# A vision tower layer on one core: the head projections from stacked parts in one pass, the list products in one pass, fillers at the seams

## The chip, the core and the metric

One core of a Trainium2 chip runs the whole kernel. A core has TensorE (matrix products, into PSUM), VectorE, ScalarE, GpSimd and SyncE (here the issuer of most transfers), each with its own instruction stream; they wait for each other by semaphores. The metric is the device time of one execution in microseconds (us), and the number quoted is the median of several.

## What is computed

The input is 32 images of 64 x 256 x 4 values. Three layers follow each other:

```
h = tok(x)                                   # local token mixing: exp-weighted sums, gate, out projection, layer norm
h = concat([cls_tok, h], axis=1)             # 257 rows of 256 columns per image
h = h + attn(layernorm(h))                   # 16 heads of 16 columns
h = h + ffn(layernorm(h))                    # shared part and top 2 of 8 experts

holo_linear(x): resonance = x @ basis.T      # 32 harmonics
                return resonance @ (amp * cos(phase)).T    # 256 columns
q, k, v = holo_linear(x) with their own basis, amp, phase; the output of the heads goes through a fourth one
```

The head projections of the title are the second half of holo_linear: from 32 resonances to 256 columns, once each for q, k and v.

## The kernel before

The program has two stages with a barrier between them. **stage_a** does the token mixing and the attention for the 32 images (called batches), **stage_b** the feed-forward part with its routing.

Products are either plain float32, which TensorE's records show as two passes each, or float32r, which they show as one. A value that needs more than one float32r holds is split in a high part (a rounding copy) and a low part (the rest), and the product is made of high x high, low x high and high x low.

In stage_a each engine runs `steps_of(step)`: a step is one batch b, cut into 16 slots n (called steps 0 to 15 in the prediction, "step n"), and in each slot stands work of five batches: the scores and exponentials of b, the row maxima of b + 1 (from slot 13 on of b + 2), the projections of b + 2, the token mixing of b + 3, and the output of b - 1. The order within a slot is written out by hand, separately for each engine, and every engine follows its own list in order. What matters here:

- `turn` (slot 2) and `resonances` (slot 3) on TensorE make the 96 resonances (3 x 32) of batch b + 2 for 256 rows; ScalarE copies them to `rT`.
- `heads_qk` (slots 4 and 5) and `heads_v` (slot 11) multiply `rT` by `Wz`, whose 96 rows are zero except for the 32 rows of q, k or v; all three write the PSUM bank 6, one after the other. For q and k, `high` on ScalarE makes the high part and `low` on VectorE the low part, in the same slots; the bank is free for the next projection when `low` is done. `heads_qk` and `heads_v` are plain float32.
- SyncE's `spread_q` and `spread_k` put the parts of q and k into `q2` and `km` by transfers; `maxima` needs them from slot 13 on. SyncE's list for a step is: `spread_k` of b + 1 (second half), the two class transfers, `spread_q` of b + 2, the store of the result `h2` of b - 1, `spread_k` of b + 2 (first half), the load of x for b + 5, the two rows of maxima.
- `maxima` on TensorE writes two banks that VectorE's `maxima` reduces; each pair waits for the reduction of the pair before. `scores` of slot n wait for the exponentials of slot n - 1.
- `mixer_sum` (slots 4, 5), `mixer_inverse` (slot 5, two reciprocals on VectorE), `mixer_y` (slot 7, the gate, two VectorE instructions) and `mixer_out` (slots 8, 9; TensorE waits for `y_ok`) belong to the token mixing of b + 3.
- `attend_out` (slot 5) multiplies the stacked 96 rows `ro` (high, low, high of the output resonances) by `wos`: one pass in float32r over 96 rows. Its low part is VectorE's `out_low` in slot 4.

Ahead of the loop, W = amp x cos(phase) is built, spread into `Wz` and used for the class row; `filler` on TensorE are products that nobody reads.

In stage_b, `listed` multiplies one-hot tiles `hot_p` and `hot_q`, written by VectorE's `pick`, to put the row numbers of the tokens in the order of their experts; they are plain float32 products of 136 columns, spread over slots of the feed-forward loop. Their result is copied to the index table `itab`.

Of the kernel before, what the change touches and what calls it, by code (L numbers as in the profile page):

```python
# [23 lines left out]
D = C * H  # L24
# [22 lines left out]
ROUND = 12582912.0  # L47

# [20 lines left out]
def stage_a(nc, ctx, sem, a, hscr, mv3, rs3, eye, mhalf, ps):  # L69
# [10 lines left out]
    def temp(*shape):  # L80
# [32 lines left out]
    Wz = sb("Wz", [3 * HARM, 3, D])  # L113
# [31 lines left out]
    rT = sb("rT", [3 * HARM, NP])  # L145
# [15 lines left out]
    wo3 = temp(D)  # L161
    wos = sb("wos", [3 * HARM, D], F32R)
# [10 lines left out]
    ro = sb("ro", [3 * HARM, L], F32R)  # L173
# [3 lines left out]
    (c_load, c_set, d_step, half_ok, mask_ok, wb_ok, ew_ok, arg_ok, cos_ok, w_ok, clsvar_ok, clsrs_ok, clsz_ok, clsT_ps,  # L177
     clsT_ok, clsr_ps, clsr_ok, clsqkv_ps, spread_ok, mix_in) = (
        sem(x) for x in ("c_load", "c_set", "d_step", "half_ok", "mask_ok", "wb_ok", "ew_ok", "arg_ok", "cos_ok", "w_ok",
                         "clsvar_ok", "clsrs_ok", "clsz_ok", "clsT_ps", "clsT_ok", "clsr_ps", "clsr_ok", "clsqkv_ps",  # L180
# [9 lines left out]
    wo_in, vb_ok, vb_in, roh_ok = sem("wo_in"), sem("vb_ok"), sem("vb_in"), sem("roh_ok")  # L190
    r_ps, r_ok, qk_ps, v_ps, v_ok, hi_ok, lo_ok = (
# [74 lines left out]
    def _(sp):  # L266
# [18 lines left out]
        for k in range(3):  # L285
            sp.dma_start(wo3[k * HARM:(k + 1) * HARM, :], W[3 * HARM:P, :]).then_inc(wo_in, 16)
# [28 lines left out]
        def step(b, p):  # L315
# [7 lines left out]
            if has(b + 2):  # L323
                spread_q(b + 2, p + 2)
# [3 lines left out]
            if has(b + 2):  # L328
                spread_k(b + 2, p + 2, 0)
# [21 lines left out]
    def _(pe):  # L351
# [71 lines left out]
        def heads_qk(j, n):  # L423

            if n == 0:
                pe.wait_ge(r_ok, j + 1)
            else:
                pe.wait_ge(lo_ok, 2 * j + 1)
            for f in range(FT):
                last = pe.matmul(ps[:, 6, f * L:(f + 1) * L], Wz[:, n, f * P:(f + 1) * P], rT[:, 0:L], start=True, stop=True)  # L430
            last.then_inc(qk_ps, 1)

        def heads_v(m):

            pe.wait_ge(lo_ok, 2 * m + 2)
            for t in range(LT):
                last = pe.matmul(ps[:, 6, t * D:(t + 1) * D], rT[:, t * P:(t + 1) * P], Wz[:, 2, :], start=True, stop=True)
            last.then_inc(v_ps, 1)

        def cls_tiles(m, p, n):  # L440

            if n == 0 and m == 0:
                pe.wait_ge(spread_ok, 1)
# [90 lines left out]
        def step(b, p):  # L534
            for n in range(NH):
# [63 lines left out]
        pe.wait_ge(clsz_ok, 1)  # L599
        for f in range(FT):  # L600
            last = pe.matmul(ps[:, 6, f:f + 1], clsz[:, f * P:(f + 1) * P], one1[:], start=True, stop=True)
        last.then_inc(clsT_ps, 1)
# [3 lines left out]
        last.then_inc(clsr_ps, 1)  # L606
        pe.wait_ge(clsr_ok, 2)
        pe.wait_ge(w_ok, 1)
        for n in range(2):
            for f in range(FT):  # L610
                pe.matmul(ps[:, 4, n * FT + f:n * FT + f + 1], Wz[:, n, f * P:(f + 1) * P], rT[:, CLS:N], start=True,
                          stop=True)
        pe.matmul(ps[0:NH, 7, 0:D], rbc[:], Wz[:, 2, :], start=True,
                  stop=True).then_inc(clsqkv_ps, 1)
        filler(5, 12)
        steps_of(step, -2, -2)
        pe.wait_ge(spread_ok, 3)
# [7 lines left out]
        last.then_inc(ot_ps, 1)  # L625
        pe.wait_ge(on_ok, LT * B + 1)
        for f in range(FT):
            last = pe.transpose(ps[:, 5, f * B:(f + 1) * B], on[0:B, 0, f * P:(f + 1) * P], eye[0:B, 0:B])
        last.then_inc(onT_ps, 1)
        pe.wait_ge(onT_ok, B + 1)  # L630
# [5 lines left out]
        pe.matmul(ps[:, 7, 0:D], ro[:, 0:P], wos[:], start=True, stop=True).then_inc(o_ps, 1)  # L636


    @block.scalar
    def _(act):  # L640
# [56 lines left out]
        def step(b, p):  # L697
            for n in range(NH):
# [11 lines left out]
                if has(b + 2):  # L710
# [14 lines left out]
                if has(b - 1):  # L725
# [3 lines left out]
                    if n == 4:  # L729
                        act.wait_ge(ro_ps, b)  # L730
                        act.activation(ro[:], ps[0:3 * HARM, 7, 0:L], ACT.Copy).then_inc(roh_ok, 1)
# [19 lines left out]
        act.wait_ge(clsT_ps, 1)  # L751
        act.activation(zT[:, :, CLS:N], ps[:, 6, 0:FT].rearrange("p (f o) -> p f o", o=1), ACT.Copy).then_inc(clsT_ok, 1)
        act.wait_ge(clsr_ps, 1)
        act.activation(rT[:, CLS:NP], ps[0:3 * HARM, 5, 16:17].broadcast_to([3 * HARM, 2]), ACT.Copy).then_inc(clsr_ok, 1)
# [7 lines left out]
        act.activation(ro[:, 0:B], ps[0:3 * HARM, 6, 0:B], ACT.Copy).then_inc(roh_ok, 1)  # L762
# [3 lines left out]
    def _(dve):  # L766
# [33 lines left out]
        def attn_stats(b, p):  # L800
# [8 lines left out]
            dve.tensor_scalar(rs2[:], mv2[:, :, 1], EPS, None, ALU.add).then_inc(ln2, 1)  # L809

# [59 lines left out]
        def step(b, p):  # L870
            for n in range(NH):
# [9 lines left out]
                if has(b + 2) and n == 4:  # L881
                    low(b + 2, p + 2, 0)
                if has(b - 1) and n == 4:
                    out_low(b - 1)
                if n == 5:
                    if has(b + 3):
                        mixer_inverse(b + 3, 0)
                    if has(b + 2):
                        low(b + 2, p + 2, 1)
                    if has(b - 1):  # L890
                        residual(b - 1, p - 1)
                    if has(b + 3):
                        mixer_inverse(b + 3, 1)
                if has(b + 3) and n == 7:
# [26 lines left out]
        dve.memset(Wz[:], 0.0)  # L921
        for t in negr:
# [20 lines left out]
        dve.tensor_scalar(clsrs[:], clsmv[:, 1:2], EPS, None, ALU.add).then_inc(clsvar_ok, 1)  # L943
# [9 lines left out]
        dve.tensor_scalar(clsz[:], clsr[:], clsmv[:, 0:1], clsrs[:], ALU.subtract, ALU.mult).then_inc(clsz_ok, 1)  # L953
# [20 lines left out]
        dve.tensor_copy(rbc[:], rT[:, CLS:N].broadcast_to([3 * HARM, NH])).then_inc(clsr_ok, 1)  # L974
        attn_stats(0, 0)
        dve.wait_ge(clsqkv_ps, 1)
# [21 lines left out]
        dve.wait_ge(wo_in, 16 * 3)  # L998
        chain(dve.tensor_copy(wos[:], wo3[0:3 * HARM, :]))
        dve.tensor_tensor(wos[2 * HARM:3 * HARM, :], wo3[2 * HARM:3 * HARM, :], wos[2 * HARM:3 * HARM, :],  # L1000
# [1092 lines left out]
```

## Time and profile before

| | |
|---|---|
| median of 3 runs | 2326.11 us (2321.05 to 2334.31) |
| profiled execution | 2322.05 us |
| its span, first to last instruction | 2320.2 us |
| mean granted TensorE clock over the span | 0.982 |
| busy: TensorE / VectorE / ScalarE / GpSimd | 2135.5 / 1413.9 / 1006.7 / 687.9 us |
| transfers: moved, HBM read, HBM written | 189.24 MB, 84.32 MB, 49.58 MB |

The profile is that of one execution. Times are us from the start of the span. A matmul's record covers its whole way through the array, so that records of neighbours overlap, and a high busy share is no proof that TensorE is at its peak. Idle time of an engine that nobody waits for costs nothing. The granted clock has two levels, 1.00 for 2.4 GHz and 0.50 for 1.2 GHz; a value between them is a stretch with both. Stage_a ends near 1276 us, stage_b begins near 1278 us.

### The profile page before, as it was taken

The page shows a single profiled execution, that of the slowest core. Times are in us where ns is not written, and L with a number is a line of the kernel's source. Part 1 is how long each engine was busy: PE and PEld are TensorE (multiplying, and loading weights), DVE is VectorE, ACT ScalarE, POOL GpSimd, SP SyncE. Part 2 cuts the span into 40 slices and gives each one's busy share as a digit, 9 for nine tenths or more (in the row PEclk, how much of TensorE's full clock was granted, in tenths as well). Part 3 has the DMA queues.
Part 4 walks back from the last instruction along what each step waited for, and adds up shares of the span by engine and source line. Part 5 has one row for each costly group of instructions (what it writes and reads, how often), then busy time and mean ns, then how long its engine had stood idle before and what let it go on. Part 6 is the DMA issues. An engine that isn't in the chain of part 4 may idle for free. (4 is left out here: it accounts for less than half of the span.)

```text
span 2320.2 us, 42607 instructions
## 1 busy us (share of the span) xinstructions
PE 2135.5 (92%) x15706; PEld 1856.2 (80%) x15706; DVE 1413.9 (61%) x3029; ACT 1006.7 (43%) x2076; POOL 687.9 (30%) x737
## 2 busy tenths in 40 slices
PE   5899999989999998999986899989999999999998
PEld 4677777767777777777764899989999888889998
DVE  7566666666666666766653454477664444444776
ACT  2145454554545455454544333322223555554332
POOL 4324232332323233232210211100002333333766
PEclk9799999999999999999998899999999999999999
DMA  2423424243342323224230533200002333333665
GB/s 78 74 50 74 72 56 77 51 83 57 70 77 51 78 55 80 64 64 77 42 66 18 190 119 129 77 28 29 28 19 80 103 104 104 105 106 102 185 184 157
DMA packets 125273, 189.24 MB, mean 82 GB/s; under 512 B 23153, under 2 KB 76418, under 8 KB 125074
## 3 DMA queue, kind: packets, MB, share of 16 engines
q1 hardware_dynamic: 101232, 134.65, 24.7%
q0 software_dynamic: 12736, 34.69, 5.2%
q10 hardware_dynamic: 11106, 17.19, 2.3%
q8 instruction: 133, 2.18, 0.4%
q14 instruction: 66, 0.54, 0.1%
HBM read 84.32 MB, written 49.58 MB: 58 GB/s over the span
## 5 line engine op out<-in xcount | busy, mean ns | idle before, releaser
L835 DVE TENSOR_REDUCE mx<-ps 128x2 f32<-128x514 f32 x512 | 350.9, 685 | 184.3 <-PE ps L467 184.3
L665 ACT ACTIVATE pT<-ps 128x514 f32<-128x514 f32 x512 | 306.7, 601 | 356.2 <-PE ps L484 351.4
L467 PE MATMUL ps<-km,q 112*128 112x258 f32 x1024 | 262.8, 338 | 102.4 <-DVE mx L835 90.4
L467 PEld LDWEIGHTS ps<-km,q 112*128 112x128 f32 x1024 | 162.4, 191 | 200.6 <-DVE mx L835 141.8
L1974 POOL DMA_INDIRECT z<-zd,itab x136 | 129.2, 950 | 484.4 <-DVE itab L1887 268.4
L484 PE MATMUL ps<-q,km 114*128 114x258 f32 x1024 | 227.5, 305 | 3.1 <-ACT pT L665 3.1
L1271 PE MATMUL ps<-zhi,whi 128*128 128x256 f32 x1056 | 217.8, 288 | 4.0 <-DVE wlo L1914 3.9
L1271 PE MATMUL ps<-zhi,wlo 128*128 128x256 f32 x1056 | 213.9, 284 | 0.0
L1271 PE MATMUL ps<-zlo,whi 128*128 128x256 f32 x1056 | 213.5, 284 | 0.0
L1299 ACT ACTIVATE sil<-ps 128x512 f32<-128x512 f32 x132 | 79.0, 598 | 280.4 <-PE ps L1271 280.4
L484 PEld LDWEIGHTS ps<-q,km 114*128 114x128 f32 x1024 | 161.2, 192 | 45.6 <-ACT pT L665 35.4
L1081 POOL TENSOR_TENSOR rs<-rs,mhalf 128x2 f32<-128x2 f32 x32 | 22.3, 696 | 518.7 <-DVE mv L867 518.7
L1271 PEld LDWEIGHTS ps<-zhi,whi 128*128 128x128 f32 x1056 | 164.2, 191 | 4.5 <-issue 4.5
L1271 PEld LDWEIGHTS ps<-zlo,whi 128*128 128x128 f32 x1056 | 164.6, 190 | 0.0
L1271 PEld LDWEIGHTS ps<-zhi,wlo 128*128 128x128 f32 x1056 | 164.2, 191 | 0.0
L1333 DVE TENSOR_TENSOR uu<-ps,sil 128x512 f32<-128x512 f32 x132 | 91.1, 690 | 112.4 <-ACT sil L1299 111.7
L1441 DVE TENSOR_TENSOR hlo<-ps,hhi 128x256 fp32r<-128x256 f32 x136 | 57.8, 425 | 164.5 <-ACT hhi L1419 164.5
L1993 POOL DMA_INDIRECT raws<-yd,idxs x130 | 131.2, 1010 | 82.7 <-PE ps L1271 41.6
L1339 DVE TENSOR_TENSOR hlo<-uu,hhi 128x512 fp32r<-128x512 f32 x132 | 96.7, 732 | 92.1 <-ACT hhi L1308 92.1
L1308 ACT ACTIVATE hhi<-uu 128x512 fp32r<-128x512 f32 x132 | 83.4, 632 | 146.7 <-DVE uu L1333 141.6
L501 PE MATMUL ps<-pT,va 128*32 128x257 f32 x2048 | 142.0, 390 | 0.0
L776 DVE RECIPROCAL rden<-ps 128x256 f32<-128x256 f32 x64 | 112.0, 1752 | 27.2 <-PE ps L389 27.2
(318 smaller groups left out, 4983.9 us busy)
## 6 DMA issues: line engine op xcount, KB each, us to landing
yd<-raws SPq DMA_DIRECT2D x136, 128.0 KB, 1.8
q<-qhi SPq DMA_DIRECT2D x128, 129.0 KB, 4.2
km<-khi SPq DMA_DIRECT2D x256, 64.5 KB, 3.2
xs<-in_x SPq DMA_DIRECT2D x64, 256.0 KB, 4.4
z<-hscr SPq DMA_DIRECT2D x46, 256.0 KB, 2.9
raws<-in_wu SPq DMA_DIRECT2D x12, 768.0 KB, 4.7
hscr<-h SPq DMA_DIRECT2D x34, 256.0 KB, 5.1
zd<-z SPq DMA_DIRECT2D x33, 256.0 KB, 2.0
```

Of the source, the lines that this page charges most:

```text
L467: last = pe.matmul(ps[:, k, 0:NP], q2[p % U][0:MAXROW, QAT[g], t * P:(t + 1) * P], km[p % 2][0:MAXROW, k, g, :], start=True, stop=True)
L484: pe.matmul(ps[:, score_bank(b, n // 2) + k, 0:NP], km[p % 2][0:MAXROW + 2, k, g, t * P:(t + 1) * P], q2[p % U][0:MAXROW + 2, QAT[g], :], ...
L501: last = pe.matmul(ps[SLOT * j:SLOT * (j + 1), 7, 0:N], va[p % 2][:, t, h, :], pT[:, h, t, :], start=False, stop=(t == LT - 1), skip_group ...
L665: act.activation(pT[:, 2 * g:2 * g + 2, t, :], ps[:, score_bank(b, n):score_bank(b, n) + 2, 0:N], ACT.Exp, scale=HD ** -0.5).then_inc(s_ok, 1)
L776: dve.reciprocal(rden[:, f, :], ps[:, 3, f * L:(f + 1) * L]).then_inc(y_step, 1)
L835: dve.tensor_reduce(mx[:, t, 2 * QAT[g]:2 * QAT[g] + 2], ps[:, 0:2, 0:N], AX_X, ALU.max, negate=True).then_inc(mx_ok, 1)
L1271: last = pe.matmul(ps[:, 2 * (u % 2) + c, m * L:(m + 1) * L], w_[:, u, at:at + P], z_[:, f, :], start=(n == 0), stop=(n == len(mm) - 1))
L1308: act.activation(hhi[:, u % 2, :], uu[:, u % 2, :], ACT.Copy).then_inc(hhi_ok, 1)
L1333: dve.tensor_tensor(uu[:, u % 2, :].rearrange("p (c l) -> p c l", c=2), ps[:, 2 * (u % 2):2 * (u % 2) + 2, L:2 * L], sil[:, u % 2, :].rear ...
L1339: dve.tensor_tensor(hlo[:, u % 2, :], uu[:, u % 2, :], hhi[:, u % 2, :], ALU.subtract).then_inc(hlo_ok, 1)
L1974: pool.indirect_dma_start(zg(i), None, zd_rows, bass.IndirectOffsetOnAxis(itab[:, i:i + 1], 0)).then_inc(zg_in[i % NG], 16)
L1993: pool.indirect_dma_start(yg[q][0:rows, (t * TOP + n) * D:(t * TOP + n + 1) * D], None, yd, bass.IndirectOffsetOnAxis(idxs[0:rows, c * LT ...
```

## The change

- The resonances of a batch are split: ScalarE's copy becomes the high part `rhi`, and VectorE makes the rest `rlo` (`res_low`, slot 4). SyncE's new `spread_r` issues nine transfers of 32 rows by 1 KB that stack high, rest and high of q, k and v in `rst`, one plane for each; TensorE waits for all nine (`r_in`). The weights are stacked likewise in `wst` (high, high, low), in float32r, and `heads_qk` and `heads_v` multiply the 96 stacked rows, filled up with zero rows to 128, in one pass.
- `heads_qk`, `high` and `low` move from slots 4 and 5 to 6 and 7 on TensorE, ScalarE and VectorE. On VectorE `low` for k now stands in slot 7 ahead of `mixer_y`. On SyncE `spread_r` stands where `spread_q` stood, and `spread_q` behind the store of `h2`.
- `wos` and `ro` also get zero rows up to 128.
- Ahead of the loop, 12 transfers instead of 3 copy W; VectorE builds `wst` and `wos` from the copies, ahead of the class row's work. The class row keeps plain float32 with `Wz` and gets its own small `rcls`. Some semaphores are merged.
- `hot_p` and `hot_q` become float32r, and `listed` single-pass products; row numbers are centred on 4096 before, and put back in the copy to `itab`.
- Fillers are added on TensorE in the last two steps and behind them, and in stage_b around the first `turn`.

```diff
+    wst = sb("wst", [P, 3, D], F32R)
-    rT = sb("rT", [3 * HARM, NP])
+    rhi = sb("rhi", [3 * HARM, L], F32R)
+    rlo = sb("rlo", [3 * HARM, L], F32R)
+    rst = sb("rst", [P, 3, L], F32R)
@@ SyncE
-        for k in range(3):
-            sp.dma_start(wo3[k * HARM:(k + 1) * HARM, :], W[3 * HARM:P, :]).then_inc(wo_in, 16)
+        for n in range(4):
+            for k in range(3):
+                sp.dma_start(w4[k * HARM:(k + 1) * HARM, n, :], W[n * HARM:(n + 1) * HARM, :]).then_inc(wo_in, 16)
...
+        def spread_r(j):
+
+            sp.wait_ge(rl_ok, j + 1)
+            if later(j):
+                sp.wait_ge(v_ps, j)
+            for place, part in enumerate((rhi, rlo, rhi)):
+                for n in range(3):
+                    sp.dma_start(rst[place * HARM:(place + 1) * HARM, n, :].bitcast(F32),
+                                 part[n * HARM:(n + 1) * HARM, :].bitcast(F32)).then_inc(r_in, 16)
...
             if has(b + 2):
-                spread_q(b + 2, p + 2)
+                spread_r(b + 2)
             if has(b - 1):
                 sp.wait_ge(h2_ok, b)
                 sp.dma_start(hscr[bass.ds(b - 1, 1)].rearrange("n p t d -> p (n t) d"), h2[:]).then_inc(h2_out, 16)
             if has(b + 2):
+                spread_q(b + 2, p + 2)
                 spread_k(b + 2, p + 2, 0)
@@ TensorE
         def heads_qk(j, n):
             if n == 0:
-                pe.wait_ge(r_ok, j + 1)
+                if j == 0:
+                    pe.wait_ge(spread_ok, 1)
+                pe.wait_ge(r_in, 16 * 9 * (j + 1))
             else:
                 pe.wait_ge(lo_ok, 2 * j + 1)
             for f in range(FT):
-                last = pe.matmul(ps[:, 6, f * L:(f + 1) * L], Wz[:, n, f * P:(f + 1) * P], rT[:, 0:L], start=True, stop=True)
+                last = pe.matmul(ps[:, 6, f * L:(f + 1) * L], wst[:, n, f * P:(f + 1) * P], rst[:, n, :], start=True, stop=True)
...
+                    if b == B - 1 and n > 0:
+                        filler(0, 1)
...
-                    if n in (4, 5):
-                        heads_qk(b + 2, n - 4)
+                    if n in (6, 7):
+                        heads_qk(b + 2, n - 6)
...
+                        if b == B:
+                            filler(0, 4)
...
+                    if n in (3, 4) and b == B:
+                        filler(0, 4)
@@ ScalarE
-                        act.activation(rT[:, 0:L], ps[0:3 * HARM, 6, 0:L], ACT.Copy).then_inc(r_ok, 1)
-                    if n in (4, 5):
-                        high(b + 2, p + 2, n - 4)
+                        if later(b + 2):
+                            act.wait_ge(r_in, 16 * 9 * (b + 2))
+                        act.activation(rhi[:], ps[0:3 * HARM, 6, 0:L], ACT.Copy).then_inc(r_ok, 1)
+                    if n in (6, 7):
+                        high(b + 2, p + 2, n - 6)
@@ VectorE
+        def res_low(j):
+            dve.wait_ge(r_ok, j + 1)
+            dve.tensor_tensor(rlo[:], ps[0:3 * HARM, 6, 0:L], rhi[:], ALU.subtract).then_inc(rl_ok, 1)
...
                 if has(b + 2) and n == 4:
-                    low(b + 2, p + 2, 0)
+                    res_low(b + 2)
                 if has(b - 1) and n == 4:
                     out_low(b - 1)
                 if n == 5:
                     if has(b + 3):
                         mixer_inverse(b + 3, 0)
-                    if has(b + 2):
-                        low(b + 2, p + 2, 1)
                     if has(b - 1):
                         residual(b - 1, p - 1)
                     if has(b + 3):
                         mixer_inverse(b + 3, 1)
+                if has(b + 2) and n in (6, 7):
+                    low(b + 2, p + 2, n - 6)
                 if has(b + 3) and n == 7:
                     mixer_y(b + 3)
...
+        dve.wait_ge(wo_in, 16 * 12)
+        plain = lambda t: t.rearrange("p (j k d) -> p k d j", j=HALF, k=2)
+        turned = lambda t: t.rearrange("p (k d j) -> p k d j", k=2, j=HALF)
+        for n in range(2):
+            for f in range(FT):
+                dve.tensor_copy(turned(wst[0:3 * HARM, n, f * P:(f + 1) * P]), plain(w4[:, n, f * P:(f + 1) * P]))
+        dve.tensor_copy(wst[0:3 * HARM, 2, :], w4[:, 2, :])
+        chain(dve.tensor_copy(wos[0:3 * HARM, :], w4[:, 3, :]))
...
@@ stage_b
+    hots = nc.alloc_sbuf_tensor_at("hots", [P, 2 * PICK * (P + NQ)], F32R, offset=raws_at + 4 * WIDE)
+    hot_p = [hots[:, n * PICK * P:(n + 1) * PICK * P] for n in range(2)]
+    hot_q = [hots[:, 2 * PICK * P + n * PICK * NQ:2 * PICK * P + (n + 1) * PICK * NQ] for n in range(2)]
...
+            pe.wait_ge(rt_step, 1)
+            filler(24)
             turn(pe, 0)
+            filler(24)
```

## Rows read from the trace of the kernel before

**Rows 1.** Table by stretches: length, busy us of each engine, granted clock, transfers.

```profile
600.00:636.80 36.80, 33.40 (x244) 26.64 (x244) 24.95 (x54) 18.54 (x37) 11.79 (x14) 1.00 0.37 67
1200.00:1202.00 2.00, 1.22 (x6) 1.01 (x5) 0.87 (x2) 0.00 (x0) 0.00 (x0) 0.59 1.07 145
1582.00:1753.00 171.00, 171.00 (x1447) 171.00 (x1447) 111.49 (x256) 43.82 (x73) 0.00 (x0) 1.00 0.08 26
```

**Rows 2.** Timeline of TensorE in one batch: start, us, line, tiles, count, idle before.

```profile
604.05 0.51 PE L467 MATMUL ps<-km,q 112*128 112x258 f32 x2
...
607.22 1.03 PE L430 MATMUL ps<-rT,Wz 96*128 96x256 f32 x4
...
608.33 1.89 PE L389 MATMUL ps<-ewT,ekv 128*128 128x256 f32 x8
...
610.53 0.28 PE L496 MATMUL ps<-pcs,vbds 128*128 128x258 f32 x1
...
613.84 0.39 PE L397 MATMUL ps<-browr,oner 128*128 128x256 f32 x1 [0.37 <-DVE rden L786]
...
618.15 0.58 PE L467 MATMUL ps<-km,q 112*128 112x258 f32 x2
...
620.41 1.03 PE L437 MATMUL ps<-Wz,rT 96*128 96x256 f32 x4
...
621.75 0.49 PE L451 MATMUL ps<-khi,bdh 128*128 128x258 f32 x2
...
622.80 0.47 PE L467 MATMUL ps<-km,q 112*128 112x258 f32 x2
```

**Rows 3.** Timeline of VectorE in the same batch.

```profile
604.59 0.69 DVE L835 TENSOR_REDUCE mx<-ps 128x2 f32<-128x514 f32 x1 [0.60 <-PE ps L467]
605.20 0.68 DVE L818 TENSOR_TENSOR qlo<-ps,qhi 128x512 fp32r<-128x512 f32 x1
605.91 0.42 DVE L813 TENSOR_TENSOR ro<-ps,ro 32x256 fp32r<-32x256 f32 x1
...
610.18 1.75 DVE L776 RECIPROCAL rden<-ps 128x256 f32<-128x256 f32 x1
...
613.10 0.69 DVE L786 SCALAR_TENSOR_TENSOR rden<-tq,rden 128x512 f32<-128x512 f32 x1
```

**Rows 4.** Timeline of ScalarE in the same batch.

```profile
608.29 0.60 ACT L658 ACTIVATE khi<-ps 128x512 fp32r<-128x512 f32 x1 [0.27 <-PE ps L430]
...
620.61 0.60 ACT L665 ACTIVATE pT<-ps 128x514 f32<-128x514 f32 x1
```

**Rows 5.** Groups of TensorE by line and shape: busy us, mean ns, idle before.

```profile
L1579 PE MATMUL ps<-raws 128*128 128x136 f32 x260 | 35.5, 279 | 0.0
...
L530 PE MATMUL ps<-wos,ro 96*128 96x256 f32 x64 | 18.8, 376 | 2.3 <-DVE ro L813 2.3
```

**Rows 6.** Timeline of SyncE's issues, at the start and in the batch.

```profile
37.01 1.87 SPq L286 DMA_DIRECT2D pT<-W  x3
...
609.69 2.52 SPq L300 DMA_DIRECT2D q<-qhi  x4
```

**Rows 7.** Transfers by line: issues, KB each, median us from issue to landing.

```profile
km<-khi SPq DMA_DIRECT2D x256, 64.5 KB, 3.2
...
pT<-W SPq DMA_DIRECT2D x3, 32.0 KB, 1.9
```

**Rows 8.** Timeline of TensorE behind longer waits, early and late in stage_a.

```profile
63.88 0.58 PE L397 MATMUL ps<-browr,oner 128*128 128x256 f32 x1 [3.40 <-DVE rden L786]
...
1200.99 0.80 PE L467 MATMUL ps<-km,q 112*128 112x258 f32 x2 [0.79 <-DVE mx L835]
...
1207.22 0.49 PE L451 MATMUL ps<-khi,bdh 128*128 128x258 f32 x2
```

**Rows 9.** Chain that ended last, first products of stage_b: start, us, line, count.

```profile
1286.93 5.46 PE ps L1271 x24
...
1294.26 2.88 PE ps L1271 x24
```

More of the change, by code:

```diff
@@ L47 @@
 ROUND = 12582912.0
+CENTRE = 4096.0
 def build(nc, a, out):
@@ L436, in heads_v @@
             for t in range(LT):
-                last = pe.matmul(ps[:, 6, t * D:(t + 1) * D], rT[:, t * P:(t + 1) * P], Wz[:, 2, :], start=True, stop=True)
+                last = pe.matmul(ps[:, 6, t * D:(t + 1) * D], rst[:, 2, t * P:(t + 1) * P], wst[:, 2, :], start=True,
+                                 stop=True)
             last.then_inc(v_ps, 1)
@@ L598, in _ @@
         pe.wait_ge(c_set, 1)
-        pe.wait_ge(clsz_ok, 1)
+        pe.wait_ge(clsn_ok, 2)
         for f in range(FT):
             last = pe.matmul(ps[:, 6, f:f + 1], clsz[:, f * P:(f + 1) * P], one1[:], start=True, stop=True)
-        last.then_inc(clsT_ps, 1)
+        last.then_inc(cls_ps, 1)
         pe.wait_ge(clsT_ok, 1)
@@ L605, in _ @@
             last = pe.matmul(ps[0:3 * HARM, 5, 16:17], basT[:, f, :], zT[:, f, CLS:N], start=(f == 0), stop=(f == FT - 1))
-        last.then_inc(clsr_ps, 1)
+        last.then_inc(cls_ps, 1)
         pe.wait_ge(clsr_ok, 2)
@@ L610, in _ @@
             for f in range(FT):
-                pe.matmul(ps[:, 4, n * FT + f:n * FT + f + 1], Wz[:, n, f * P:(f + 1) * P], rT[:, CLS:N], start=True,
+                pe.matmul(ps[:, 4, n * FT + f:n * FT + f + 1], Wz[:, n, f * P:(f + 1) * P], rcls[:, 0:1], start=True,
                           stop=True)
         pe.matmul(ps[0:NH, 7, 0:D], rbc[:], Wz[:, 2, :], start=True,
-                  stop=True).then_inc(clsqkv_ps, 1)
+                  stop=True).then_inc(cls_ps, 1)
         filler(5, 12)
         steps_of(step, -2, -2)
-        pe.wait_ge(spread_ok, 3)
+        pe.wait_ge(spread_ok, 4)
         pe.wait_ge(ones_in, 16 * 2 * 2)
@@ L921, in _ @@
         dve.memset(Wz[:], 0.0)
+        dve.memset(wst[3 * HARM:P, :, :].bitcast(F32), 0.0)
+        dve.memset(wos[3 * HARM:P, :].bitcast(F32), 0.0)
+        dve.memset(rst[3 * HARM:P, :, :].bitcast(F32), 0.0)
+        dve.memset(ro[3 * HARM:P, :].bitcast(F32), 0.0)
         for t in negr:
@@ L973, in _ @@
         dve.wait_ge(clsr_ok, 1)
-        dve.tensor_copy(rbc[:], rT[:, CLS:N].broadcast_to([3 * HARM, NH])).then_inc(clsr_ok, 1)
+        dve.tensor_copy(rbc[:], rcls[:, 0:1].broadcast_to([3 * HARM, NH])).then_inc(clsr_ok, 1)
         attn_stats(0, 0)
-        dve.wait_ge(clsqkv_ps, 1)
+        dve.wait_ge(wo_in, 16 * 12)
[6 more added lines that the diff above has]
+        chain(dve.tensor_copy(wos[0:3 * HARM, :], w4[:, 3, :]))
+        rows = slice(2 * HARM, 3 * HARM)
+        for n in range(2):
+            for f in range(FT):
+                dve.tensor_tensor(turned(wst[rows, n, f * P:(f + 1) * P]), plain(w4[rows, n, f * P:(f + 1) * P]),
+                                  turned(wst[rows, n, f * P:(f + 1) * P]), ALU.subtract)
+        dve.tensor_tensor(wst[rows, 2, :], w4[rows, 2, :], wst[rows, 2, :], ALU.subtract).then_inc(spread_ok, 1)
+        dve.wait_ge(cls_ps, 3)
         chain(dve.tensor_copy(clsh[:], ps[:, 4, 0:2 * FT].rearrange("p (n f) -> p n f", n=2)))
@@ L1180, in stage_b @@
     spot_p, spot_q = (raws[:, n * T * TOP:(n + 1) * T * TOP] for n in range(2))
-    hot_p = [raws[:, WIDE + n * PICK * P:WIDE + (n + 1) * PICK * P] for n in range(2)]
-    hot_q = [raws[:, WIDE + 2 * PICK * P + n * PICK * NQ:WIDE + 2 * PICK * P + (n + 1) * PICK * NQ] for n in range(2)]
+    hots = nc.alloc_sbuf_tensor_at("hots", [P, 2 * PICK * (P + NQ)], F32R, offset=raws_at + 4 * WIDE)
+    hot_p = [hots[:, n * PICK * P:(n + 1) * PICK * P] for n in range(2)]
+    hot_q = [hots[:, 2 * PICK * P + n * PICK * NQ:2 * PICK * P + (n + 1) * PICK * NQ] for n in range(2)]
     gates = sb("gates", [P, T, TOP])
@@ L1591, in places, with filler @@
                 pe.matmul(ps[:, 6, NE:2 * NE], ones[:], mask[:, BANK:WIDE], start=True, stop=True).then_inc(pos_ps, 1)
+            def filler(count):
+                for i in range(count):
+                    pe.matmul(ps[:, 2, 0:P], ones[:], ones[:], start=True, stop=True)
+            pe.wait_ge(rt_step, 1)
+            filler(24)
             turn(pe, 0)
+            filler(24)
             for k in range(XN):
@@ L2073, in layout @@
     row = row[:, :B * LT + 1]
-    o["codes"] = f(row.astype(np.float32))
+    o["codes"] = f(row.astype(np.float32) - CENTRE)
     o["rowid"] = f(np.arange(P, dtype=np.float32)[:, None])
```

45 lines of the change are left out of this document (25 added, 20 removed).

## The prediction

> **What bounds the kernel now.** Three views are read, in this order. First the table by stretches: a batch of the first stage takes 36.8 us, of which TensorE is busy 33.40 and VectorE 24.95, and the stretch in the second stage where the lists are made has TensorE busy in all of its 171 us [rows 1]. So TensorE's instructions count at their full price in the second stage, but in the first 3.4 us of each batch are waits, and the timelines must say where. The second view is TensorE's timeline of one batch, the third those of VectorE and ScalarE [rows 2 to 4]. In them the reader is to see which engine releases each step around the head projections. All times below are on this batch's clock.
>
> The query projection at step 4 lies between two pairs of maxima. The second pair starts at 604.05 and VectorE reduces it from 604.59, right after the one before: the projection fills a wait that the maxima impose. The key projection at step 5 is real cost: it starts at 607.22 and the second sum at 608.33. The value projection at step 11 starts at 620.41, while ScalarE's exponentials run from 620.61 for 0.60, and the next scores need them: it too fills a wait [rows 2 to 4].
>
> The sum is made against the profiled execution, 2322.05 us with a span of 2320.2; the median of the runs is 2326.11, so 4 us (0.2%) lie between them, inside the runs' own spread of 13.
>
> **Head projections, TensorE's side.** Two matmuls of 256 columns in two passes each become two in one pass. The row for a 96-row single pass says 376 ns a piece, the one for 128 rows 0.28 us at 610.53 [rows 5, 2]; I read the 0.10 us between them as a second walk over the columns, and with the rows filled up take 0.11 us between starts, an estimate. Of the three projections and the output projection only what stands at step 5 shortens the path: the key projection leaves, the output projection takes its start and half its time, and the second sum begins at 607.45 and not 608.33, 0.88 us sooner. Step 4 and step 11 gain nothing, since maxima and exponentials set their ends.
>
> **Head projections, the new wait.** At step 4 VectorE subtracts (0.42 us, as the output part's subtraction of the same width) where it now makes the query's low part, 605.20, so the rests are there at 605.62 [rows 3]. SP then issues nine transfers. Its own rows give 0.62 to 0.63 us for each, whatever they carry [rows 6]; the ninth starts at 605.65 + 8 x 0.62 = 610.6. Transfers of the same form (32 rows of 1 KB) land 1.9 us after their issue [rows 7], so TensorE may start at 612.5. It reaches its new place, after the scores of step 6, at 610.53 - 0.88 = 609.65. It waits 2.85 us, and behind this wait stand the values, the scores of step 7 and all that ScalarE and VectorE make of them. Bounds: 3.2 us to land, as the key transfers' row has it, adds 1.3; rows of VectorE that overlap by some hundredths may take 0.2 off. No row shows an issue much under 0.6, and below that the new wait can't shrink.
>
> The Trainium skill, DMA: Bandwidth & Descriptors, section Rules for kernel authors, speaks against this part: many small transfers should be joined, as under 64 KB one pays mostly overhead; the nine carry 32 KB each. Its section Latency and other measured facts gives about 0.6 us to the first byte; were that the landing, the sum below would be 30 x 1.3 = 39 us less (an estimate from that page). The trace's 1.9 decides.
>
> **Head projections, what is late next.** From 612.6: the query's two passes end at 613.0; ScalarE's high part takes 0.60 [rows 4], 613.7; VectorE's low part 0.68 [rows 3], 614.45; the keys start at 614.5. ScalarE has the exponentials of step 7 in front of the keys' high part, so that ends at 615.9, and the low part at 616.6. Only behind it does VectorE, in its new order, multiply the gate: two instructions of 0.69, until 618.0. TensorE's first output sum of the mixer waits for that; it starts at 618.05, where it now starts at 613.84, the gate being ready at 613.79 [rows 2, 3]. **That is 4.2 us later per batch.** Even with transfers that take no time the order alone costs 2 us: query at 609.7, its low part not before the reciprocal that starts at 610.18 (0.65 sooner) and the step's maximum are through, 612.5, keys' low part 614.4, gate 615.8.
>
> Behind step 8 the batch runs as before, its gaps being waits for maxima and exponentials that move along. On SP the key and query transfers start at 616.6 and not 609.69 [rows 6]: twelve issues, the last at 623.45, landed at 626.65 by 3.2 us. The first maxima that need them stand at 622.80 now and at 627.0 then: hidden, by 0.35. If not, up to 1 us more. SP's issues rise from 25 to 34 a batch, 21 us of 41: the transfer of the last result is queued behind the nine, the query's behind that result, and neither has a reader near. ScalarE's new wait for the last batch's transfers is long met.
>
> So 30 full batches x 4.2 = 126 us, 120 to 165 with the bounds.
>
> **The clock.** Each batch then has TensorE idle for 2.85 us and, 3 us on, for 2.4. The trace has such places: after 3.40 us without work the mixer's output at 63.88 starts at double durations, and late in the stage, where several waits follow each other, the last of 0.79 us, the granted clock is 0.59 at 1200 to 1202, that is 2.4 GHz for a part and 1.2 for the rest [rows 8, 1]. The same instructions, from the maxima of step 10 to the class products of step 12, then took 1207.22 - 1200.99 = 6.23 us against 621.75 - 618.15 = 3.60: 2.6 us for a fall [rows 8, 2]. Nothing shows how often the new waits would bring one; between none and all 30 batches (0 to 78 us) I take 17, 44 us, rather more than half, since each of the two new waits is three times that last one.
>
> **Start.** Twelve transfers at 0.62 take SP from 37.0 to 44.5 [rows 6], behind VectorE's work there. Then eleven VectorE instructions of at most 0.42 stand ahead of the class rows, partly hidden. The first batch's projections have little beside them, so that nearly all of 8 x 0.62 + 1.9 = 6.9 us stands bare: the gate that TensorE waited for until 63.88 [rows 8] comes about 6 us later. The second batch: 4. Memsets: 1. Together 11 us, 6 to 16.
>
> **Lists.** 260 records become 130, so the group's 35.5 us halve [rows 5] in a stretch where TensorE never rests [rows 1]; as a record's 279 ns overlap their neighbours', I take 15 us saved. VectorE's instructions keep their number and have 171 - 111 = 60 us to spare there. Bounds: 18 by the halved busy time, 0 if both passes stay.
>
> **Fillers.** The first 24 projections of the second stage take 5.46 us where the next take 2.88 [rows 9]; kept warm they gain 2.6, and the last result's chain before some 2; the fillers inside the last two steps may cost as much as 2. I take 4, between 0 and 6. Centring the list values, the moved buffers and fewer semaphores cost nothing on any busy engine.
>
> **Sum:** 2322 + 126 + 44 + 11 - 15 - 4 = 2484, told as 2485. Its own range: 2322 + 120 + 0 + 6 - 18 - 6 = 2424 to 2322 + 165 + 78 + 16 = 2581.
>
> **The rivals.** First, transfers hidden, order not: if SP's nine overlap each other and the clock holds, each batch loses 2 us: 2322 + 60 + 5 - 19 = 2368. For it: the landing row, 1.9 us, is short. Against it: SP's rows, one after another without a gap. Second, on the other side, faster: the nine are there before 609.65 and the gate doesn't wait for the keys. Then step 5's 0.88 us counts, 28 us over 32 batches, and the sum is 2322 - 28 - 19 = 2275. It decides at 609.65 for the transfers, which needs issues of some 0.25 us, and at 613.79 for the gate; the rows have 0.62 and 618. Third, the two sides cancel at about 0.4 us a batch: 2322. That the zero rows don't bring the single pass to full rate is a rival to the matmul's price only: 0.2 us in each projection, inside the wait.
>
> **How the numbers follow.** Forecast 0.66; order only, 2368: 0.14; faster, 2275: 0.15; within 0.5%: 0.05. A measurement of this kernel can tell about 0.5% from no change. So slower 0.80, same 0.05, faster 0.15. The range takes the forecast's own, less the corner where every bound falls high at once, down to the first rival: 2360 to 2565.
>
> **What would show it.** Right: TensorE idle in each batch before the query projection, released by a transfer of the stacked parts, 2 to 4 us; a second wait for the gate at step 8; a batch of 41 to 44 us; granted clock under 1.00 in the first stage; list records halved at the same spacing. Wrong: nine issues in under 3 us, or a gate ready before 614; a clock of 1.00 throughout takes the 44 us back alone.

## The result and the profile after

The changed kernel takes **2576.67 us** (median of four runs, 2572.55 to 2577.67) against 2324.1 us of the kernel before beside it: a ratio of **1.1075**, 95% interval 1.1038 to 1.1112. That is slower, as forecast, but by 253 us where 159 were forecast, and outside the range by 12 us. The profiled execution has a span of 2575.9 us, 255.7 more than before.

Where these 255.7 us lie is read from ScalarE's rounding of the resonances (`rhi`, before `rT`), which stands once in each batch. Between two of them lay 36.8 us in most batches before; now the mean of 30 batches is 45.08 (from 97.86 to 1450.33 us), and before it was 36.58 over 30: 30 x 8.5 = 255 us. The batch ahead of those is 7.6 us longer, the first rounding 0.3 later, the way from the last one to the second stage's first products 5.6 longer, and the rest of the second stage 13.1 shorter. The sum is 255.7.

One batch, by stretches of TensorE (columns as in [rows 1]: length, busy time of PE, PEld, DVE, ACT, POOL, granted clock, transfers). Here the rounding stands at 587.97. The batch is one of the shorter ones, with 43.41 us to the next rounding:

```profile
588.00:600.40 12.40, 8.30 (x49) 7.28 (x49) 8.14 (x11) 3.29 (x7) 0.00 (x0) 1.00 0.10 25
600.40:605.00 4.60, 4.48 (x27) 2.70 (x27) 0.69 (x1) 2.04 (x4) 0.00 (x0) 0.63 0.16 58
605.00:607.10 2.10, 0.10 (x1) 0.00 (x0) 2.00 (x4) 0.64 (x2) 0.00 (x0) 1.00 0.02 7
607.10:611.00 3.90, 3.66 (x13) 3.00 (x13) 2.32 (x9) 0.17 (x1) 0.69 (x1) 0.56 1.01 155
...
616.30:631.30 15.00, 13.47 (x112) 10.57 (x109) 9.62 (x23) 10.28 (x21) 10.15 (x11) 1.00 0.22 58
```

Two stretches run at a granted clock of 0.63 and 0.56, a mixture of 2.4 GHz and 1.2; in the one-us slices from 601 to 604 and from 608 to 610 it is 0.50. Each stands right behind a wait. Not every batch is like this one: in ten of the thirty the clock falls behind the first wait and is still at 0.50 when TensorE stands idle in the second. The next batch is one of them; there it stays at 0.50 until past 658, its gate being at 649.83:

```profile
648.00:649.00 1.00, 0.09 (x1) 0.00 (x0) 1.00 (x2) 0.60 (x1) 0.00 (x0) 0.50 0.00 0
649.00:650.00 1.00, 0.17 (x1) 0.17 (x2) 0.96 (x3) 0.00 (x0) 0.00 (x0) 0.50 0.19 66
```

TensorE's timeline of the first of these two batches shows the waits and what the clock does to like instructions:

```profile
597.38 0.40 PE L505 MATMUL ps<-q,km 114*128 114x258 f32 x2
600.48 0.60 PE L450 MATMUL ps<-rst,wst 128*128 128x256 f32 x2 [2.70 <-DMA rst<-rhi]
...
601.22 1.96 PE L522 MATMUL ps<-pT,va 128*32 128x257 f32 x16
...
607.13 0.39 PE L415 MATMUL ps<-browr,oner 128*128 128x256 f32 x1 [2.03 <-DVE rden L818]
...
607.88 2.05 PE L420 MATMUL ps<-outw,rden 128*128 128x256 f32 x4
...
611.99 1.11 PE L420 MATMUL ps<-outw,rden 128*128 128x256 f32 x4
...
613.63 1.09 PE L522 MATMUL ps<-pT,va 128*32 128x257 f32 x16
...
616.34 0.49 PE L472 MATMUL ps<-khi,bdh 128*128 128x258 f32 x2
...
617.39 0.47 PE L488 MATMUL ps<-km,q 112*128 112x258 f32 x2
```

The values take 1.96 us behind the first wait and 1.09 later, the output sums 2.05 and 1.11. SyncE's issues and VectorE's instructions ahead of the two waits:

```profile
593.59 1.77 SPq L318 DMA_DIRECT2D rst<-rhi  x3
595.41 1.86 SPq L318 DMA_DIRECT2D rst<-rlo  x3
597.30 1.86 SPq L318 DMA_DIRECT2D rst<-rhi  x3
```

```profile
593.15 0.41 DVE L845 TENSOR_TENSOR rlo<-ps,rhi 96x256 fp32r<-96x256 f32 x1
...
601.74 0.69 DVE L854 TENSOR_TENSOR qlo<-ps,qhi 128x512 fp32r<-128x512 f32 x1 [1.92 <-ACT qhi L688]
605.07 0.69 DVE L854 TENSOR_TENSOR klo<-ps,khi 128x512 fp32r<-128x512 f32 x1 [2.63 <-ACT khi L688]
605.67 0.68 DVE L815 SCALAR_TENSOR_TENSOR tq<-tq,ps 128x512 f32<-128x512 f32 x1
606.39 0.69 DVE L818 SCALAR_TENSOR_TENSOR rden<-tq,rden 128x512 f32<-128x512 f32 x1
```

The chain of the prediction stands there link by link: rests, nine issues of some 0.6 us, landing, query, low part, key, low part, gate. TensorE's waits between 110 and 1300 us (total, times, longest) have the same two at their head, behind the maxima's, which were there before:

```profile
PE ps L488 <- DVE mx L871: 85.2, 132, 1.0
PE ps L450 <- DMA rst<-rhi: 74.4, 27, 3.8
PE ps L415 <- DVE rden L818: 50.5, 27, 2.0
```

The gains are there too. The list products have one record where there were two, and the output projection takes 288 ns where it took 376 (lines by shape, against [rows 5]); the experiments below show that the zero rows have little part in this. The first 24 products of the second stage take 4.60 us in the chain that ended last, against 5.46 [rows 9]:

```profile
L1634 PE MATMUL ps<-hots 128*128 128x136 f32 x130 | 18.3, 263 | 0.0
...
L551 PE MATMUL ps<-wos,ro 128*128 128x256 f32 x64 | 13.3, 288 | 1.8 <-DVE ro L849 1.8
```

```profile
1555.69 4.60 PE ps L1326 x24
...
1562.04 3.03 PE ps L1326 x24
```

### The profile page after: what moved, and what is told of

Its sections match the earlier page's. It is cut to its first block and busy times, and to the rows that moved or that the text cites. A ratio compares the mean times of both kernels' runs of the same rounds, so it can differ in the third digit from the quotient of the medians.

```text
span 2575.9 us, 42573 instructions
## 1 busy us (share of the span) xinstructions
PE 2236.1 (87%) x15486; PEld 1925.2 (75%) x15486; DVE 1430.6 (56%) x3075; ACT 1002.6 (39%) x2076; POOL 685.7 (27%) x737
## 5 line engine op out<-in xcount | busy, mean ns | idle before, releaser
L488 PE MATMUL ps<-km,q 112*128 112x258 f32 x1024 | 296.7, 376 | 121.4 <-DVE mx L871 107.3
L488 PEld LDWEIGHTS ps<-km,q 112*128 112x128 f32 x1024 | 191.0, 221 | 218.4 <-DVE mx L871 147.2
L505 PE MATMUL ps<-q,km 114*128 114x258 f32 x1024 | 253.0, 333 | 15.7 <-ACT pT L695 15.6
L505 PEld LDWEIGHTS ps<-q,km 114*128 114x128 f32 x1024 | 183.8, 218 | 69.9 <-issue 36.3
L522 PE MATMUL ps<-pT,va 128*32 128x257 f32 x2048 | 168.0, 448 | 0.0
```

Source lines behind the costliest of these rows:

```text
L488: last = pe.matmul(ps[:, k, 0:NP], q2[p % U][0:MAXROW, QAT[g], t * P:(t + 1) * P], km[p % 2][0:MAXROW, k, g, :], start=True, stop=True)
L505: pe.matmul(ps[:, score_bank(b, n // 2) + k, 0:NP], km[p % 2][0:MAXROW + 2, k, g, t * P:(t + 1) * P], q2[p % U][0:MAXROW + 2, QAT[g], :], ...
L522: last = pe.matmul(ps[SLOT * j:SLOT * (j + 1), 7, 0:N], va[p % 2][:, t, h, :], pT[:, h, t, :], start=False, stop=(t == LT - 1), skip_group ...
```

## The experiments

The theory: each batch is late for three reasons that can be told apart, the wait for nine transfers, the new order at the gate, and TensorE's clock falling behind both waits. The rival: the falls cost little, and the order does it all. All runs are read by one table. It cuts a batch at four events of the timelines, the rounding, TensorE's first output sum (L415, the gate), the first class product (L472), the first product of the maxima behind it (L488, which needs the query's and the key's transfers), and the next rounding; means over the 30 full batches (31 in the kernel before and in the moved one), in us. Each ratio is to the kernel before as timed beside that run.

| kernel | rounding to gate | gate to class products | class to maxima | maxima to rounding | batch | time, ratio to before |
|---|---|---|---|---|---|---|
| before | 13.63 | 7.81 | 1.09 | 14.09 | 36.62 | 2324 |
| changed | 18.80 | 11.12 | 1.12 | 14.04 | 45.08 | 2576.67, 1.1075 |
| e1_warm | 18.03 | 7.82 | 2.67 | 14.87 | 43.38 | 2529.74, 1.0884 (1.0861 to 1.0906) |
| e2_three | 15.61 | 10.51 | 1.17 | 14.01 | 41.30 | 2456.49, 1.0564 (1.0538 to 1.0589) |
| e3_yfirst | 17.01 | 9.50 | 3.12 | 14.97 | 44.60 | 2568.83, 1.1054 (1.1033 to 1.1075) |
| e5_moved | 16.19 | 10.42 | 1.29 | 14.13 | 42.02 | 2486.97, 1.0700 (1.0678 to 1.0722) |
| e7_warm_early | 18.08 | 7.82 | 1.10 | 14.02 | 41.03 | 2459.89, 1.0582 (1.0560 to 1.0604) |
| e8_hifirst | 15.61 | 10.14 | 1.28 | 14.05 | 41.08 | 2456.68, 1.0566 (1.0542 to 1.0590) |
| e9_all | 13.69 | 8.52 | 2.26 | 14.46 | 38.93 | 2384.76, 1.0255 (1.0233 to 1.0278) |
| e10_hifirst_warm | 15.61 | 7.83 | 2.73 | 14.60 | 40.77 | 2450.87, 1.0556 (1.0518 to 1.0594) |

**Work in both waits (e1_warm).**

```diff
+                    if n == 6:
+                        pe.wait_ge(rl_ok, b + 3)
+                        filler(6, 11)
                     if n in (6, 7):
                         heads_qk(b + 2, n - 6)
...
+                    if n == 8:
+                        pe.wait_ge(y_step, 3 * (b + 3) + 2)
+                        filler(3, 9)
```

> The changed kernel with two added stretches of products that nobody reads: eleven of 512 columns ahead of the query projection (TensorE starts them when the low part of the resonances stands, so that they fall into the wait for the nine transfers) and nine ahead of the mixer's output. What is waited for stays as it is. Theory (the clock's falls are the larger half of the loss): the changed kernel's batch is 45.1 us against 36.6; 5.3 us of the 8.5 are the later gate, part of that already at the slow clock. With the falls gone the granted clock of the first stage is above 0.97 where it was 0.86, a batch is about 41 us, and the time about 2577 - 30 x 4 = 2457 us (2430 to 2490). Rival (the falls cost little, the order of the work sets the batch): the clock rises, but the batch stays at 44 to 45 us and the time within 2560 to 2580. Second rival (fillers run past the wait): PE still busy with them when the transfers have landed, time above 2577.

Measured: 2529.74 us, between the two. The clock held behind the two waits, and the stretch from gate to class products went back to 7.82. But the next stretch grew by 1.55 and the last by 0.83. One batch of TensorE's timeline, and its waits from 110 to 1300 us:

```profile
589.38 2.66 PE L373 MATMUL ps<-wqr 128*128 128x512 f32 x11
592.26 0.50 PE L450 MATMUL ps<-rst,wst 128*128 128x256 f32 x2 [0.22 <-DMA rst<-rhi]
...
595.38 2.24 PE L373 MATMUL ps<-wqr 128*128 128x512 f32 x9
597.56 0.38 PE L415 MATMUL ps<-browr,oner 128*128 128x256 f32 x1
...
607.76 0.47 PE L488 MATMUL ps<-km,q 112*128 112x258 f32 x2 [1.36 <-DMA km<-klo]
```

```profile
PE ps L488 <- DMA km<-klo: 47.1, 27, 2.5
...
PE ps L450 <- DMA rst<-rhi: 12.0, 25, 1.5
```

The fillers fit (592.26 is 12.52 us behind the rounding, where 600.48 was 12.51 in the changed kernel), so they don't run past the wait. The nine at the gate fit too: the gate starts 0.05 us behind VectorE's last instruction for it, as in the changed kernel. A new wait took part of the gain: SyncE's six transfers of the key now land behind TensorE's need. In 15 of the 29 batches behind the first one the rest of the batch took 15.4 us or more instead of 14.0, as the clock fell once more: behind a wait of 1.94 at 522.48 a pair of the maxima's products takes 0.80 (at 524.63), otherwise 0.50.

**The same, with the transfers earlier (e7_warm_early).** To tell whether that wait is the whole of the difference:

```diff
         def spread_q(j, p):
-            sp.wait_ge(lo_ok, 2 * j + 2)
+            sp.wait_ge(lo_ok, 2 * j + 1)
...
         def spread_k(j, p, f):
+            sp.wait_ge(lo_ok, 2 * j + 2)
```

> The run with fillers in both waits, and one thing more: SP sends the query's six transfers as soon as the query's low part stands, no longer behind the key's, so that the key's six end about 2.1 us earlier. Theory (in the run with fillers the clock's 4.1 us a batch came back, but 2.4 were lost again, as the key's transfers landed 1.6 us after TensorE's need and the wait brought a fall of its own): the wait on the key's low part goes from 1.70 to under 0.3 us, a batch from 43.4 to about 41, the time from 2530 to 2530 - 30 x 2.3 = 2460 us (2445 to 2480). Rival (SP is full, the transfers only trade places): 2515 or more.

Measured: 2459.89 us, as the theory has it. The granted clock between 110 and 1300 us is 1.00 (0.86 in the changed kernel):

```profile
110.00:1300.00 1190.00, 1050.69 (x7383) 835.30 (x7382) 730.00 (x1544) 527.60 (x1058) 335.53 (x401) 1.00 0.36 66
```

```profile
PE ps L489 <- DMA km<-klo: 1.6, 4, 0.5
```

With the clock held and the key's transfers in time, a batch takes 41.03 us. So of the 8.46 us lost in a batch, **4.41 are wait and order, and 4.05 are the clock**: 0.72 between rounding and gate (18.80 - 18.08), 3.30 behind it (11.12 - 7.82).

**Three transfers in place of nine (e2_three).**

```diff
-                for n in range(3):
+                for n in range(1):
                     sp.dma_start(rst[place * HARM:(place + 1) * HARM, n, :].bitcast(F32),
...
-                pe.wait_ge(r_in, 16 * 9 * (j + 1))
+                pe.wait_ge(r_in, 16 * 3 * (j + 1))
...
```

> The changed kernel with the three transfers of the stacked parts for the query's plane alone; the planes of keys and values stay zero, so six of nine transfers are left out and the keys and values of the projections are zeros. Theory (the wait is SP's nine issues one after another): the three land about 3.7 us earlier (six times 0.62), the wait of 2.70 us ahead of the query projection is gone; the order alone then costs 2.0 us a batch, and as no wait is left ahead of the query at most one fall of the clock a batch stays, at the gate: 38.6 us a batch without it, 41 with it; the time 2390 to 2455 us. Rival (the wait is the landing or the low part itself, not the issues): a wait of 1 us or more on the transfers stays and the time is above 2500.

Measured: 2456.49 us, 1.5 above the upper edge. The wait on the transfers is gone (1.4 us in one batch are all that is left of it), the gate comes 15.61 - 13.63 = **1.98 us** late, and its wait still brings a fall: 10.51 from gate to class products. That fall is 2.7 us a batch.

```profile
PE ps L415 <- DVE rden L818: 65.0, 29, 2.3
```

**All nine, the high part first (e8_hifirst).** A way to keep the data and lose the wait:

```diff
-            sp.wait_ge(rl_ok, j + 1)
+            sp.wait_ge(r_ok, j + 1)
...
-            for place, part in enumerate((rhi, rlo, rhi)):
+            for place, part in ((0, rhi), (2, rhi), (1, rlo)):
+                if place == 1:
+                    sp.wait_ge(rl_ok, j + 1)
```

> The changed kernel with all nine transfers, in another order: SP sends the six of the high part as soon as ScalarE has rounded it, some 5 us before the low part stands, and only the three of the low part behind that. Theory (the wait ahead of the query projection is the time that SP spends on nine issues behind the low part, so three are left behind it): issues end at 7.5 us after the rounding and not at 11.3, the wait of 2.7 us goes to 0.3 or less, the batch is that of the run with three transfers, 41.3 us, and the time 2456 us (2440 to 2475), with a right result. Rival (the six crowd out the other transfers, or more data lands later): the wait stays over 1 us, 2500 or more.

Measured: 2456.68 us. One batch of SyncE's queue (the rounding stands at 838.04), and TensorE's waits from 110 to 1300 us:

```profile
838.45 3.68 SPq L320 DMA_DIRECT2D rst<-rhi  x6
843.68 1.78 SPq L320 DMA_DIRECT2D rst<-rlo  x3
```

```profile
PE ps L417 <- DVE rden L820: 64.9, 29, 2.3
...
PE ps L452 <- DMA rst<-rlo: 0.2, 1, 0.2
```

Six of the nine fit into the 5.2 us in which VectorE has not yet come to the low part. What made the wait was the number of issues queued behind the low part: all nine are still sent, and in both kernels they land in 1.9 us on the median. The Trainium skill, DMA: Bandwidth & Descriptors, section Rules for kernel authors, would join such small transfers; no run here did, and this one shows that nine small ones needn't be waited for.

**The order alone, in the kernel before (e5_moved).** Head projections, high and low parts and the query's transfers two steps later; nothing else:

```diff
-                    if n in (4, 5):
-                        heads_qk(b + 2, n - 4)
+                    if n in (6, 7):
+                        heads_qk(b + 2, n - 6)
...
```

> The kernel before with one thing changed: the two head projections, their high and low parts and the query's transfers stand two steps later, at steps 6 and 7, in the order of the changed kernel. No stacked parts, no nine transfers, two-pass projections as before, lists and fillers as before. Theory (the order alone delays the gate by about 2 us, and the wait at the gate then brings a fall of the clock that lasts to the class products): in the run with three transfers the gate came 1.98 us later than before and the stretch from gate to class products took 10.51 against 7.81; here the same, with 0.3 us more for the second pass: 36.6 + 2.3 + 2.7 = 41.6 us a batch, 2324 + 150 = 2474 us (2450 to 2495), granted clock of the first stage about 0.93. Rival (falls come from the wait on the transfers and hang over to the gate): without that wait no fall, 2324 + 30 x 2.3 = 2393 us. Rival below: the move is hidden, 2324.

Measured: 2486.97 us. The gate comes 2.56 us late, with two passes instead of one, and the fall behind it costs 2.61. Order and clock alone, without a stacked part or a new transfer, make 5.40 of the 8.46 us that the changed kernel loses in a batch, here with the two-pass products.

```profile
PE ps L396 <- DVE rden L785: 63.1, 28, 2.3
```

**The gate ahead of the key's low part (e3_yfirst).** In VectorE's step 7 the two lines changed places:

```diff
-                if has(b + 2) and n in (6, 7):
-                    low(b + 2, p + 2, n - 6)
                 if has(b + 3) and n == 7:
                     mixer_y(b + 3)
+                if has(b + 2) and n in (6, 7):
+                    low(b + 2, p + 2, n - 6)
```

> The changed kernel with VectorE's multiplication of the gate ahead of the key's low part of step 7, where it stood behind it. All nine transfers and the first wait stay. Theory: the gate is ready 0.7 to 2.0 us earlier, TensorE's wait of 2.03 us ahead of the mixer's output goes under 0.8, and with it the second fall of the clock; the first wait (2.7 us) and its fall stay: a batch of 41 to 43 us, the time 2450 to 2520 us. Rival (the gate is held by the reciprocal and the step's maxima, or by the first wait alone): the wait stays above 1.5 us and the time above 2550.

Measured: 2568.83 us: the rival's time, but not for its reason. TensorE's wait at the gate is gone altogether and the gate comes 1.79 us sooner, but the key's low part, and with it the key's transfers, come later. The wait moved there, and a fall with it:

```profile
PE ps L488 <- DMA km<-klo: 57.9, 20, 4.2
```

**All three changes of order (e9_all), and e8 with fillers at the gate (e10_hifirst_warm).** The first joins the diffs of e8, e7 and e3 without fillers; the second adds the nine fillers of e1 to e8.

> The changed kernel with three changes of order and nothing else: SP's six transfers of the high part ahead of the low part, the query's six transfers behind the query's low part alone, VectorE's gate ahead of the key's low part. No fillers in the first stage. Theory (what is left of the loss in the run with the high part first is 2.0 us of order and 2.5 of clock a batch, both from the gate standing behind two low parts): the gate is ready about 14.2 us after the rounding of the resonances where the kernel before has 13.6, the wait there goes from 2.24 to 0.8 us or less, the clock holds as at the kernel before's wait of 0.46; the key's transfers land 0.7 to 1 us late: 36.6 + 0.6 + 0.8 = 38 us a batch, 2324 + 30 x 1.4 + 8 - 18 = 2356 us (2335 to 2385). Rival (the clock falls at the new wait on the key's transfers in place of the gate's): 2324 + 30 x 3.9 - 10 = 2430 us.

> The run with the high part first, and the nine products of 512 columns ahead of the mixer's output, so that TensorE has work in its wait for the gate. Theory: in the run with the high part first the gate came 2.0 us and the stretch from gate to class products 2.3 us later than before; the fillers take the 2.3 back and leave the 2.0 of order, and the key's transfers land up to 0.5 us late: 38.6 to 39.1 us a batch, 2324 + 30 x 2.25 + 8 - 18 = 2382 us (2365 to 2400), granted clock of the first stage above 0.97. Rival (the clock's loss returns as a wait on the key's transfers, as it did with fillers in the changed kernel): 2430 or more.

Measured: 2384.76 us for the first, the top end of the forecast: the gate is back at 13.69, its wait at 0.3 us, but TensorE waits 1.28 us for the key's transfers on the mean, and behind the first batch 13 of 29 have a stretch as long as a fall makes it (five behind the gate, eight behind the keys). For the second 2450.87: here the rival held. The clock's gain behind the gate (10.14 to 7.83) came back as a wait on the keys (2.73 where 1.28 was) and falls behind it, so that the batch gained 0.31 us. TensorE's waits for the key in the two runs, in the same order:

```profile
PE ps L491 <- DMA km<-klo: 38.3, 25, 3.5
```

```profile
PE ps L490 <- DMA km<-klo: 51.4, 29, 3.7
```

**The other parts without the heads (e4_old_heads, e6_lists).** The kernel before with the new second stage, the fillers of the last steps and the zero rows on `wos` and `ro`; and the kernel before with the new second stage alone.

```diff
-                    dve.tensor_copy(itab[:], ps[:, 5, 0:NQ]).then_inc(list_ok, 1)
+                    dve.tensor_scalar(itab[:], ps[:, 5, 0:NQ], CENTRE, None, ALU.add).then_inc(list_ok, 1)
...
-    hot_p = [raws[:, WIDE + n * PICK * P:WIDE + (n + 1) * PICK * P] for n in range(2)]
+    hots = nc.alloc_sbuf_tensor_at("hots", [P, 2 * PICK * (P + NQ)], F32R, offset=raws_at + 4 * WIDE)
+    hot_p = [hots[:, n * PICK * P:(n + 1) * PICK * P] for n in range(2)]
```

> The kernel before with the other parts of the change alone: the single-pass list products with their centring, the fillers of the last batch and of the output's end, the zero rows of the output's weights and result; head projections, their order and all transfers as before. Theory (what the second stage gained and the ends gained is real and independent of the heads): 2324 - 13 for the second stage - 1 to 5 for the ends = 2305 to 2312 us. Rival (the second stage's gain came from the first stage's lateness, or the list products need their two passes' time anyway): 2324 within 3 us.

> The kernel before with the second stage of the change alone: single-pass list products with centred values, and the 48 small products at the stage's start; no zero rows on the output's weights, no fillers in the last batch. Theory (the 18 us of the run with old heads are the lists, 13 us by the second stage's length, and the rest lies in the last batches): 2324 - 13 = 2311 us (2306 to 2316). Rival (the fillers of the last batch and the output's rows are worth nothing): 2305.

Measured: **2304.79 us**, ratio 0.9918 (0.9901 to 0.9936), for the first, and 2310.48, ratio 0.9944 (0.9926 to 0.9963), for the second. Lists and the 48 small products give 12 us, the other parts some 6 more (the two intervals overlap a little). The first, a shade under its range, is faster than both kernels, by 0.8% against the kernel before: the change without its heads. It also has the zero rows on the output projection, behind the same products as before, and there the 376 ns stay at 371. In e5_moved, where the key projection no longer stands ahead of it, 96 rows take 293, against 288 with the zero rows in the changed kernel. So what goes ahead sets this record, and the zero rows change it by 5 ns (lines by shape, e4_old_heads and e5_moved):

```profile
L531 PE MATMUL ps<-wos,ro 128*128 128x256 f32 x64 | 18.5, 371 | 1.1 <-DVE ro L823 1.1
```

```profile
L529 PE MATMUL ps<-wos,ro 96*128 96x256 f32 x64 | 13.5, 293 | 3.0 <-DVE ro L812 3.0
```

## Why the prediction was off

**Direction and mechanism: right.** The query's wait was forecast at 2.85 us and is 2.70 in this batch; the query starts 12.51 us behind the rounding, forecast 12.64. The gate was to come 4.2 us late, 126 us in all; with the clock held (e7_warm_early) a batch is 4.41 longer, 132 us. The order alone was to cost 2.0 a batch; e2_three and e8_hifirst give 1.98. The first rival (transfers hidden, 2368) was right in that step and wrong in its time: the fall at the gate comes without the wait for transfers too, and e8_hifirst stands at 2457.

**The clock: the term that failed.** It was put at 17 falls of 2.6 us, 44 us, with a bound of 78. It is 30 x 4.05 = **122 us**. Two things were mis-sized. How often: nothing in the trace of before told, and rather more than half of the batches was a guess; the stretch from gate to class products is longer than 9.0 us, against 7.8 before, in 29 of 30 batches. And how much a batch: it has two new waits, and the prediction paid for one fall. The clock falls behind both, or falls once and stays low through both, and that costs 4.05, of which 3.30 lie behind the gate. For a single fall the 2.6 read from one place late in the first stage [rows 8] was a fair price: where the gate's wait is the only long one it costs 2.61 (e5_moved) and 2.70 (e2_three). As the upper bound took the same 2.6 for all batches, with one fall in each, the range inherited the error. With 122 in place of 44 the sum would be 2562, 16 under the profiled execution's 2577.67.

**The key's transfers: right only by the clock's help.** They were called hidden by 0.35 us. In the changed kernel they are (TensorE waits 2.2 us for them in all), but there the slow clock delays the need. With the clock held they were 1.55 us a batch too late, and 0.83 more went to falls (e1_warm). The issues as such were the forecast's; that TensorE would come sooner when anything else improves was not thought of.

**The small terms.** Start: 11 forecast, 8 measured (0.3 and 7.6). Lists and first fillers: 15 and 2.6 forecast; the second stage is 13.1 shorter, its first 24 products gained 0.9, and e6_lists gains 12. The way from the last rounding to the second stage, where some 2 were to be gained, is 5.6 longer; what makes it so was not tried. Everything besides the heads: 19 forecast, 18 measured (e4_old_heads). Zero rows: the 0.10 us between 96 and 128 rows were read as a second walk over the columns, and that reading was wrong, since e5_moved has 96 rows at 293 ns and e4_old_heads 128 at 371; the forecast hangs little on it.

**Still open.** Why the falls differ in length. From the gate to the class products the changed kernel takes 9.0 to 12.25 us in 29 batches, and late in the stage 11.6, 10.7 and 12.2 follow each other again and again; the 11.6 are batches in which the clock fell once, ahead of the gate. In the moved kernel (e5_moved), where the wait at the gate is 2.24 to 2.26 us in all full batches but the first two, the stretch comes in three lengths, 9.1 to 9.5 (12 times), 10.6 to 10.7 (7) and 11.9 to 12.2 (10). Nor is the price of the fall behind the first wait measured by itself: 0.72 us is what it adds up to the gate, and how much it adds behind the gate was not separated.

## What to carry to other kernels

A wait that is put into a stage of TensorE costs its length and, where the clock falls behind it, the doubled work after it as well: price both, and as the upper bound take a fall behind every such wait in every repetition. When a new chain of transfers hangs on a late result, look which of them could start on a part that is ready sooner; here six of nine could, and the wait was gone. A margin under half a us on a busy queue is no cover, for the next improvement uses it up, and a change of several parts should be measured in parts: the heads cost 272 us, and the rest gained 18.

## What the runs showed of the hardware

A wait of 2.26 us, with none over 0.3 in the steps just ahead of it, was followed by a fall in batch after batch (e5_moved); waits of 0.54 and 1.00 earlier in the changed kernel's batch were not, its clock being 1.00 from 588 to 600.4. Yet in e9_all waits of 0.86 and 0.34 us close together were in one batch (the output sums at 850.83 take 2.06 us instead of 1.11), and in most other batches the same waits were not. Products that nobody reads, put into the waits, held the granted clock at 1.00 and paid, with 20 products of 512 columns in a batch, 117 us (e7_warm_early with the key's transfers in time, against the changed kernel). The key's transfers of the high part land in 3.2 us on the median in the kernel before [rows 7], in 3.7 in the changed one and in 4.0 in e9_all; why was not tried.
